# Graph attention on one core: scans that reach into neighbouring chunks, selections by comparison, and a bound on how far second-layer gathers run ahead

**Profiler page.** The page is one execution under the profiler, slowest core; times in us unless marked ns, Lnnn a source line. Parts: engine busy times, 40 slices in busy tenths (PEclk is TensorE's granted clock), DMA queues, the critical chain, the costliest instruction groups (busy, mean ns, idle before and its releaser), DMA issues. The chain is left out here.

```text
span 415.0 us, 5689 instructions
## 1 busy us (share of the span) xinstructions
PE 256.2 (62%) x1493; PEld 181.7 (44%) x1493; DVE 295.7 (71%) x807; ACT 177.9 (43%) x494; POOL 253.5 (61%) x360
## 2 busy tenths in 40 slices
PE   0316586742587685845976988768471864775770
PEld 0215364531365463533654755535251643553550
DVE  2999889998999989799998548500232477684881
ACT  5432355733455425642255232463441038182563
POOL 7569754558796878685678541115777777776000
PEclk9999895995688866895799789976575868595896
DMA  7959737743764575442452230002444455545001
GB/s 299 376 111 326 256 117 231 221 146 129 229 230 154 137 265 133 153 142 61 122 159 72 75 108 15 28 13 70 107 115 114 108 127 140 146 110 155 6 24 56
DMA packets 24517, 57.95 MB, mean 140 GB/s; under 512 B 6592, under 2 KB 14912, under 8 KB 22432
## 3 DMA queue, kind: packets, MB, share of 16 engines
q0 software_dynamic: 10032, 31.77, 28.0%
q1 hardware_dynamic: 14448, 25.77, 17.5%
HBM read 53.20 MB, written 4.33 MB: 139 GB/s over the span
## 5 line engine op out<-in xcount | busy, mean ns | idle before, releaser
L1014 POOL DMA_INDIRECT e_ring<-in_kv,e_col_i x78 | 78.3, 1003 | 39.9 <-issue 21.6
L1014 POOL DMA_INDIRECT e_ring<-table,e_col_i x78 | 74.5, 955 | 25.3 <-issue 22.9
L1390 PE MATMUL e_po<-e_weighted,e_sel_edges 128*128 128x264 f32 x158 | 49.2, 465 | 8.3 <-DVE e_weighted L1642 8.2
L1390 PEld LDWEIGHTS e_po<-e_weighted,e_sel_edges 128*128 128x128 f32 x158 | 35.6, 234 | 19.1 <-DVE e_weighted L1642 11.9
L1461 DVE MAX8 e_raw<-e_search 128x8 bf16<-128x256 bf16 (+1 forms) x88 | 41.5, 513 | 1.1
L1111 ACT ACTIVATE e_search<-e_search 128x2048 bf16<-128x2048 int32 x16 | 30.6, 1910 | 26.1 <-DVE e_raw L1461 17.7
L1334 PE MATMUL e_pq<-e_left,e_sel_rows 128*128 128x256 bf16 x156 | 35.0, 321 | 0.0
L1020 POOL TENSOR_SCALAR e_sel_rows<-e_search,e_half 128x384 bf16<-128x384 f32 (+4 forms) x17 | 30.9, 1825 | 0.6 <-ACT e_search L1139 0.4
L1642 DVE TENSOR_TENSOR e_weighted<-e_ring,e_pc 128x528 f32<-128x528 f32 (+1 forms) x42 | 26.8, 677 | 5.4 <-PE e_po L1390 4.1
L1390 PE MATMUL e_po<-e_left,e_search 128*128 128x264 f32 x84 | 27.6, 489 | 1.8 <-DVE e_left L1642 1.8
L1295 PE MATMUL e_pt<-e_identb,e_sel_rows 128*128 128x128 bf16 x156 | 19.9, 265 | 13.5 <-ACT e_search L1162 7.6
(11 more groups left out here) (213 smaller groups left out, 625.3 us busy)
## 6 DMA issues: line engine op xcount, KB each, us to landing
e_search<-in_adj SPq DMA_DIRECT2D x16, 1024.0 KB, 7.0
table<-e_hx SPq DMA_DIRECT2D x16, 136.0 KB, 2.1
e_ring<-in_kv SPq DMA_DIRECT2D x1, 2112.0 KB, 13.4
out<-e_prod SPq DMA_DIRECT2D x16, 128.0 KB, 2.3
e_ring<-in_kv,e_col_i POOLq DMA_INDIRECT x78, 3.9
e_ring<-table,e_col_i POOLq DMA_INDIRECT x78, 2.9
e_xres<-in_x SPq DMA_DIRECT2D x2, 512.0 KB, 7.3
e_xres<-in_x SPq DMA_DIRECT2D x3, 256.0 KB, 8.3
```

The costliest lines, as they stand in the source:

```text
L1014: nc.gpsimd.indirect_dma_start(out=rings[layer][:, q % RING[layer], :], out_offset=None, in_=kv if layer == 0 else table, in_offset=bass.I ...
L1390: last = nc.tensor.matmul(po[n % 2][:, 0:CV], selection(layer, q, 1)[:, 0, :], weighted[plan.weighed_into(b)][:, j * CV:(j + 1) * CV], sta ...
```

**Starting point.**

| what | us |
|---|---|
| median of three runs | 421.71 |
| profiled execution: its own time | 418.74 |
| its span in the profile | 415.0 |
| busy in the span: VectorE / TensorE / GpSimd / ScalarE | 295.7 / 256.2 / 253.5 / 177.9 |
| 0 to 235 us: busy VectorE / TensorE / GpSimd / ScalarE | 203.75 / 141.91 / 167.10 / 102.55 |
| 235 to 284.18 us (first second-layer gather): the same | 23.06 / 38.69 / 11.93 / 21.17 |
| 284.18 to 415 us: the same | 68.94 / 75.63 / 74.46 / 54.14 |
| second layer: selections copied out by ScalarE into `e_search` (16 of 512 columns) | 9.4 |
| span in which the chain of waits names the second layer's gathers on GpSimd | 12% |

**Task.**

```python
def _L0_gnn_ref(x1, x2, v, adj):      # attention over neighbours
    scores = einsum('hnd,hmd->hnm', q * SCALE, k)
    scores = where(adj > 0, scores, -9e15)
    out = einsum('hnm,hmd->hnd', softmax(scores, -1), vv)

def _L1_gnn_ref(x, adj, W_w, W_b, a): # graph attention, softmax over axis 1
    h = (x @ W_w.T + W_b).reshape(N, H, D)
    e = leaky_relu(s_src[:, None, :] + s_dst[None, :, :], 0.2)
    e = where(adj[:, :, None] == 0, -1e9, e)
    return elu(einsum('ijh,jhd->ihd', softmax(e, 1), h))

x = layernorm(x + _L0_gnn_ref(x, x2, v, adj))
x = layernorm(x + _L1_gnn_ref(x, adj, W_w, W_b, a))
```

**Change tried.** Five parts:

1. `select` (the comparison that makes `e_sel_rows`) goes from GpSimd to VectorE.
2. `carry` and `fix` are gone. The scores are transposed three times, from the chunk before, the chunk itself and the chunk after; the scans run over the chunk and `REACH` edges on either side (32; 128 for the group of node 0's tile). The penalties are wider, and only two kinds of flags are left of four.
3. In the second layer the selection of edges is no longer transposed and copied: `choose` compares, on VectorE, the row numbers 1 to 128 with the row of each edge (`row_of`), 78 times 128x128. The row number rides through the list as one more column (`width` is KEEP + 3).
4. A second-layer gather for chunk q waits until the weights are back of every group that ended ten or more chunks earlier (`behind`).
5. The scheduler's times and dependences follow.

```diff
+REACH = (32, 128, 32, 32, 32, 32, 32)
+RUN_ON = 10
+    def behind(self, q):
+        return sum(self.q0[g] + self.C[g] + RUN_ON <= q for g in range(len(GROUPS)))
 # gather, GpSimd
+                    if layer and plan.behind(q) > plan.behind(q - 1):
+                        pool.wait_ge(s("weight_turned"), NG + plan.behind(q))
 # select
-                    nc.gpsimd.tensor_scalar(sel_rows[:, q * P:(q + n) * P], far[:, i % 2, 0:n * P], half[:, k:k + 1], None, ALU.is_le)
+                    v.tensor_scalar(sel_rows[:, q * P:(q + n) * P], far[:, i % 2, 0:n * P], half[:, k:k + 1], None, ALU.is_le)
 # flags, GpSimd: four steps to two
-                    own.did(nc.gpsimd.tensor_scalar(to[2], rels, part_no[:], -BIG, ALU.is_le, ALU.mult))
-                    nc.gpsimd.tensor_scalar(to[3], ends, part_left[:], -BIG, ALU.is_gt, ALU.mult)
 # turn, PE
-                    nc.tensor.transpose(softmax[bank_of(n)][0:CH, 0:P], score[:, n % 2, 0:plan.C[g], :]..., ident[:])
+                    for j in range(3):
+                        last = nc.tensor.transpose(softmax[bank_of(n)][0:CH, j * P:(j + 1) * P], score[:, n % 2, j:j + plan.C[g], :]..., ident[:])
 # carry, PE
-                    nc.tensor.matmul(softmax[bank_of(n)][0:CH, P:P + 1], shift_up[0:CH, 0:CH], run[0:CH, 0, P - 1:P], start=True, stop=True)
-                    nc.tensor.matmul(softmax[bank_of(n)][0:CH, P + 1:P + 2], shift_down[0:CH, 0:CH], run[0:CH, 1, 0:1], start=True, stop=True)
 # scan, VectorE
-                    st.did(v.tensor_tensor_scan(run[0:CH, 0, :], pens[0:CH, g, 0:P], softmax[bank_of(n)][0:CH, 0:P], -BIG, ALU.add, ALU.max))
-                    v.tensor_tensor_scan(run[0:CH, 1, ::-1], pens[0:CH, g, P:2 * P][:, ::-1], run[0:CH, 0, ::-1], -BIG, ALU.add, ALU.max)
+                    st.did(v.tensor_tensor_scan(run[0:CH, 0:P + 2 * X], first, turned[0:CH, P - X:2 * P + X], -BIG, ALU.add, ALU.max))
+                    st.did(v.tensor_tensor_scan(to_end[:, ::-1], final[:, ::-1], to_end[:, ::-1], -BIG, ALU.add, ALU.max))
 # fix, VectorE
-                    st.did(v.scalar_tensor_tensor(out=top[0:CH, :], in0=pens[0:CH, g, 2 * P:3 * P], scalar=softmax[bank_of(n)][0:CH, P:P + 1], in1=run[0:CH, 1, :], op0=ALU.add, op1=ALU.max))
-                    st.did(v.scalar_tensor_tensor(out=top[0:CH, :], in0=pens[0:CH, g, 3 * P:4 * P], scalar=softmax[bank_of(n)][0:CH, P + 1:P + 2], in1=top[0:CH, :], op0=ALU.add, op1=ALU.max))
 # choose, VectorE, in place of turn_edges (PE) and copy_edges (ACT) in layer 1
-    for q, m in plan.quads_ahead:
-        put("PE", 0.1 * m + 0.15, 80, ("turn_edges", 1, q, m), ...)
-        put("ACT", 0.13 * m + 0.1, 80, ("copy_edges", 1, q, m), ...)
+    for q in range(NQ):
+        put("DVE", 0.14, 80, ("choose", q), ("find", NG - 1), last_rows(NK - 1), ("sums",) + where[len(where) // 2 - 1] if q >= PLACES_AHEAD else None)
+                    v.tensor_scalar(selection(1, q, 1)[:, 0, :], row_no[:], row_of[:, q:q + 1], None, ALU.is_equal)
```

More of the change, by code:

```diff
@@ L125, in __init__ @@
             self.quads[g] = quads
-        self.quads_ahead = [(q, min(4, self.n_chunks - q)) for q in range(0, self.n_chunks, 4)]
+        self.pens_at, at = [], 0
+        for x in REACH:
+            self.pens_at.append((at, at + P + 2 * x))
+            at += 2 * P + 3 * x
+        self.pens_width = at
+        self.pen_turns = [[(0, 1)] if 2 * P + 3 * x <= 512 else [(0,), (1,)] for x in REACH]
     def reporting(self, b):
@@ L240, in turned, with last_pens @@
     def turned(layer, q):
-        quads = plan.quads_ahead if layer else [quad for g in range(NG) for quad in plan.quads[g]]
-        return [("copy_edges", layer, a, m) for a, m in quads if a <= q < a + m][0]
+        if layer:
+            return ("choose", q)
+        return [("copy_edges", a, m) for g in range(NG) for a, m in plan.quads[g] if a <= q < a + m][0]
+    def last_pens(name, g):
+        return (name, g, len(plan.pen_turns[g]) - 1)
     def scored(b):
@@ L287, in gather_stages @@
             else:
-                after += [("store", NK - 1), ("weigh",) + where[len(where) // 2 - 1]]
+                after += [("store", NK - 1), ("weigh",) + where[len(where) // 2 - 1], ("back", 1, plan.behind(q) - 1) if plan.behind(q) else None]
             put("POOL", 1.25, 100 * layer + g, ("gather", layer, q), *after, lag=2.5)
@@ L310, in edge_stages @@
         for q, m in plan.quads[g] if layer == 0 else []:
-            put("PE", 0.1 * m + 0.15, rank + 0.5, ("turn_edges", 0, q, m), ("move", g), holds="pt")
+            put("PE", 0.1 * m + 0.15, rank + 0.5, ("turn_edges", q, m), ("move", g), holds="pt")
             before = ("sums",) + where[plan.batch_of[0, q + m - 1 - TURNED]] if q + m > TURNED else None
-            put("ACT", 0.13 * m + 0.1, rank + 0.5, ("copy_edges", 0, q, m), ("turn_edges", 0, q, m), before, frees="pt")
+            put("ACT", 0.13 * m + 0.1, rank + 0.5, ("copy_edges", q, m), ("turn_edges", q, m), before, frees="pt")
         one_before = bank_before(plan, n)
[L315 to L319, removed]
+        put("PE", 0.7, rank - 0.3, ("turn", layer, g), scores, one_before and ("weigh",) + where[one_before - 1], listed(NQ - 1) if n == NG - 1 else None)
+        put("DVE", 2.2 if g == BIG_GROUP else 1.5, rank - 0.3, ("scan", layer, g), ("turn", layer, g), last_pens("copy_pens", g), ("exp",) + divmod(n - 1, NG) if n else None)
+        put("ACT", 0.35, rank - 0.3, ("exp", layer, g), ("scan", layer, g), ("back",) + divmod(n - 1, NG) if n else None)
         put("PE", 0.5, rank - 0.3, ("back", layer, g), ("exp", layer, g))
@@ L872, in edge_pass, with edges_turned, pens_turned @@
                 u += 1
-        def edges_turned(layer, q):
-            return [turns_before[st] for st in turns_before if st[0] == "turn_edges" and st[1] == layer and st[2] <= q < st[2] + st[3]][0]
+        def edges_turned(q):
+            return [turns_before[st] for st in turns_before if st[0] == "turn_edges" and st[1] <= q < st[1] + st[2]][0]
+        def pens_turned(g):
+            return turns_before["turn_pens", g, len(plan.pen_turns[g]) - 1]
         def sel(q):
@@ L1145, in _ @@
                 elif stage[0] == "copy_pens":
-                    g = stage[1]
+                    g, i = stage[1:3]
                     CH = plan.C[g] * H
-                    act.wait_ge(s("edges_turned"), turns_before["turn_pens", g] + 1)
-                    nc.scalar.copy(pens[0:CH, g, :], pt[0:CH, :]).then_inc(s("turns_copied"), 1)
+                    n = pens_at(g, plan.pen_turns[g][i][-1])[1] - pens_at(g, plan.pen_turns[g][i][0])[0]
+                    at = pens_at(g, plan.pen_turns[g][i][0])[0]
+                    act.wait_ge(s("edges_turned"), turns_before["turn_pens", g, i] + 1)
+                    nc.scalar.copy(pens[0:CH, at:at + n], pt[0:CH, 0:n]).then_inc(s("turns_copied"), 1)
                 elif stage[0] == "copy_edges":
[L1151 to L1162, removed]
+                    _, q, m = stage
+                    act.wait_ge(s("edges_turned"), turns_before["turn_edges", q, m] + 1)
+                    if q + m > TURNED:
+                        act.wait_ge(s("sums_done"), plan.reports_by(plan.batch_of[0, q + m - 1 - TURNED]))
+                    nc.scalar.copy(selection(0, q, m).rearrange("p c r -> p (c r)"), pt[:, 0:m * P]).then_inc(s("turns_copied"), 1)
                 elif stage[0] == "copy_src":
@@ L1286, in _ @@
                     at_least(pe, "turns_copied", turns_before[stage])
-                    for i in range(4):
-                        last = nc.tensor.matmul(pt[0:CH, i * P:(i + 1) * P], flags[:, g % 2, i, 0:CH], identb[:], start=True, stop=True)
+                    at = 0
+                    for which in plan.pen_turns[g][i]:
+                        some = flags[:, g % 2, which, :]
+                        if which == 0:
+                            nc.tensor.matmul(pt[0:CH, at:at + X], some[:, 0:CH], identb[:, P - X:P], start=True, stop=True)
+                            at += X
+                        nc.tensor.matmul(pt[0:CH, at:at + P], some[:, H:H + CH], identb[:], start=True, stop=True)
+                        last = nc.tensor.matmul(pt[0:CH, at + P:at + P + X], some[:, 2 * H:2 * H + CH], identb[:, 0:X], start=True, stop=True)
+                        at += P + X
                     last.then_inc(s("edges_turned"), 1)
                 elif stage[0] == "turn_edges":
-                    _, layer, q, m = stage
+                    _, q, m = stage
                     pe.wait_ge(s("const_ready"), N_CONST)
@@ L1353, in _ @@
                         pe.wait_ge(s("list_read"), NG)
[L1354 to L1361 removed]
+                    for j in range(3):
+                        last = nc.tensor.transpose(softmax[bank_of(n)][0:CH, j * P:(j + 1) * P], score[:, n % 2, j:j + plan.C[g], :].rearrange("p c h -> p (c h)"), ident[:])
+                    last.then_inc(s("scores_turned"), 1)
                 elif stage[0] == "back":
@@ L1515, in _ @@
```

(21 more changed lines are left out.)

119 lines of the change are left out of this document (52 added, 67 removed).

**Predicted.** VectorE paces the list stage to about 235 us, TensorE and ScalarE work follows to 284, then GpSimd's gathers pace until some 30 us before the end. Savings of 1, 4 and 3 us make 8: 413 us, range 402 to 423.

**Outcome.** The edit saved 2.7% of the run time.

The changed kernel takes 409.2 us (median of 10 runs, 407.02 to 412.26), the kernel before 420.29 us (10 runs, 419.03 to 424.83). The ratio is 0.9728, 95% interval 0.9688 to 0.9767: 2.7% faster, 11.1 us. The forecast was 413 us.

What follows compares the result with a forecast made beforehand.

Steps and rivals of the forecast that it cites:

- The scans: Carry and two VectorE steps go, scans lengthen: 1 us a group, about 4 us in first stage, 3 us near end.
- The selection pieces: First stage: 17 pieces leave GpSimd, where they cost 30.9 us, for VectorE, at most 13 us, taken as 10.
- the 7 us: First stage: of roughly 10 us of VectorE rows swollen by GpSimd contention, 7 expected to go with the pieces.
- the two rows that the prediction read: VectorE beside GpSimd: four-element copy at 1004 ns, 128-element step at 1241 ns where its sibling takes about 0.37 us.
- The middle: 235 to 284 us: 78 transposes and 9.4 us of ScalarE copies vanish, comparisons run on half-idle VectorE; 4 us saved.
- its way to slower: Pieces cost 13 us, swollen rows stay, comparisons at 0.35 us hold up first scores: about 427 us; slower 0.14.
- The gate: Second layer: falls where weights have mostly come back already; no time booked for it.
- The gathers' rate: Second layer from 284 us: GpSimd's 78 gathers, one every 1.25 us, set the pace; rate untouched by the change.

**Why the prediction was right, and where its sum was not.**

**Main cause.** The kernel is faster because the maxima of the softmax groups no longer need the chain behind each scan: two one-column matmuls on TensorE and two 128-element VectorE steps that wait for them. With the wide scans as the only change, and the halved flags and the row number column that come with them, the kernel took 405.85 us (0.9624 of before), and with that chain put back behind them, its results unused, 414.95 us (0.9875). The chain is worth 9.1 us by the medians and 10.5 by the ratios. Its return also rebuilt the order of the other work, which no run holds fixed; with the pieces' move a rebuilt order made 1.6 us. The whole change took 409.2 us and not 405.85, because its third part, the comparisons, costs 4.6 us.

**The scans: right mechanism, too small.** The prediction had 1 us for each group, and counted 4 us in the list stage and 3 us near the end, 7 in all, after the cost of the wider scans. The sum over all 14 groups was there in the profile of before: 11.5 us busy and 6.9 us of VectorE waiting for the carry, against 4.0 us that the wider scans add. The runs showed 9.1 us for the chain, before the wider scans are taken off: 3.2 us in the list stage, where VectorE is the limit, 3.5 us in the middle, 2.0 us in the tail and 0.3 between. So the two stages that the prediction counted were about right or too high; the middle was the one to which it gave nothing for scans, though two first-layer groups end in it one behind the other.

**The selection pieces: sign wrong.** The prediction had 10 us of pieces against 7 us of VectorE rows that GpSimd no longer swells, a loss of 3 us. With the pieces alone moved the kernel took 414.02 us with the old order (0.9785) and 415.62 us with a rebuilt one (0.985): a gain of 6 to 9 us by the ratios. The pieces cost VectorE 9.3 us there and 8.6 us in the kernel after, near the estimate; the term that was mis-sized is the 7 us. 13.0 us of other VectorE time went, since its busy time over the whole span fell from 295.7 to 292.0 us. Of the two rows that the prediction read, the 72x128 step shrank (794 to 351 ns on average over its two), and the four-element copy did not (1004 and 1006 ns): it ran beside another GpSimd step. The rest was spread over a dozen other rows: 3.0 us on the sixteen 128x2048 products (1400 ns on average before, but 1217 ns in the median and 2655 at the longest), 1.9 us on a 128x192 comparison, 1.4 and 1.0 us on two single 128x256 steps with one input. Beside the wide scans the balance was near the predicted one: with 8.6 us of pieces moved to VectorE, its busy time rose from 287.2 to 288.1 us, so only 7.6 us went, and the move is worth little, 1.3 us (405.85 against 404.58; 2.0 by the ratios).

**The middle: wrong sign again.** The prediction had 4 us from the 78 transposes and the 9.4 us of ScalarE copies that vanish, since VectorE was half idle there. They lay in idle time: with transposes, copies and unused comparisons together the kernel took 409.14 us, with the comparisons alone 409.2. And the comparisons stand in front of work that the chain waits for: with the transposes put back in their place the kernel took 404.58 us. VectorE being half idle over a stage did not mean that it was idle when the chain came to it: the last group's first scan began 0.9 us after its scores behind eight comparisons, and its weighting 1.6 us after its weights behind eighteen. The prediction named this, at 0.35 us each, only as its way to slower. They took 0.21 us each of VectorE's busy time (a single row 0.28 to 0.29), where the scheduler had been told 0.14; told 0.29, and nothing else changed, the kernel took 404.87 us. The loss itself is plain, but 4.6 us is a loose size. With the pieces on GpSimd the comparisons and the gate cost 6.6 us (405.85 to 412.41), with profiles at one mean clock (0.796, 0.797); in the kernel after, the profiled executions with and without them, both at a low mean clock (0.741, 0.737), are 1.0 us apart. How much of the 4.6 us goes through TensorE's clock stays open.

**The gate: right.** It was given nothing and is worth nothing: without it the kernel took 408.08 us (0.9724 against 0.9728). The gathers' rate was called untouched, and it is, 97.0 us before and 98.1 us after from the first of the 78 to the last.

**The total.** The forecast was 413 us with 402 to 423; 409.2 came out. Added one after the other by medians, the parts are: the scans 14.4 us (420.29 to 405.85) where 7 were booked, the pieces and the gate beside them 1.3 us (to 404.58) where a loss of 3 was booked, the comparisons a loss of 4.6 us (to 409.2) where a gain of 4 was; by the ratios 15.8, 2.0 and -6.3 us. That the forecast came so near was luck in part: these errors, 7.4 and 4.3 us one way and 8.6 the other, largely cancel. Two of the three parts had the wrong sign. Of the scans' 14.4 us the chain is 9.1; about 2 lie outside the profile's span (own time over span 3.74 us before, 1.62 with the scans alone), which no row could have told.

**Left open.** What the 2 us outside the span are, and at least 3 us of the scans' gain that are in neither (14.4 less 9.1 less 2.1). The wider scans' own cost, 4.0 us of VectorE's busy time, is inside the 405.85 us as well, so what made up for it is open too; against this stands that the kernel before's median moved by 2.8 us between sets. The 2 us are gone in every kernel with the wide scans (1.6 to 2.0 us over the span), there in the two that only moved the pieces (3.62 and 3.84), and not tied to carry and fix, with which they stay away (1.71). The halved flags (GpSimd was busy 253.5 us before and 247.1 with the wide scans and the chain), the constants made at the start and the smaller number of instructions go with the scans and weren't separated. And the parts do not add up: the pieces' move is worth 6 to 9 us alone, 1 to 5 us beside the other parts.

**What to carry to other kernels.**

A short side trip to another engine in the middle of a chain costs its steps and its wait once for every repetition: sum the rows and their idle time over all repetitions, in every stage, before pricing its removal. Work that is moved into an engine's idle time is free only if it does not stand in front of the chain in that engine's fixed order; give a scheduler the measured duration, and look at what is queued ahead of the first instruction that waits for the chain. Moving elementwise work from GpSimd to VectorE can lower VectorE's own busy time, so sum what each of VectorE's rows takes over its quickest time before pricing such a move, and look which GpSimd instruction ran beside the long ones. Before a granted clock is used as a reason, look whether the matmuls of that stretch have the durations of that clock.

**What the runs showed of the hardware.**

**GpSimd work swells VectorE rows.** In the kernel before a 128x192 comparison with two inputs took 2.23 us on VectorE while GpSimd ran a 128x1024 step beside it, against 0.36 us at its quickest, and a 128x2048 bf16 product 2.65 us against 1.20 us. Rows with one input swell too: a four-element copy took 1.85 us beside a 128x1024 subtraction on GpSimd, where the seven copies of that line, of one to four elements, took 0.16 us in the median. The MAX8 rows, with one input, did not: 416 ns on average for 256 elements with the pieces on GpSimd and with them on VectorE, 681 and 682 ns for 512. With the 17 pieces on VectorE the sixteen 128x2048 products took 19.4 us instead of 22.4, but one kernel with the pieces on GpSimd (wide scans, chain put back) shows 19.9 us: which rows swell hangs on what stands beside them. The Trainium skill, page "GPSIMD Engine Reference", section 1 (Specifications), says that GpSimd's SBUF interfaces are shared with VectorE and that there is contention with VectorE instructions that have two SBUF inputs or run in a two-port mode. The two-input rows and the MAX8 rows agree; in which mode the copy ran no trace here shows.

**A granted clock of 1.00 can be no record at all.** From 20 to 40 us the profiles of six kernels read a granted TensorE clock of 0.56 or 0.57 on average, those of five, the kernel before among them, 1.00. It looks as if one idle stretch had left the clock at either level. Here are two windows of the kernel after, then of the one with the comparisons priced at 0.29 us (TensorE alone: us, busy, granted clock, DMA share, GB/s):

```profile
24.00:27.00 3.00, 0.00 (x0) 0.50 0.73 178
...
36.00:39.00 3.00, 2.62 (x11) 0.50 1.05 325
```

```profile
24.00:27.00 3.00, 0.00 (x0) 1.00 0.67 174
...
36.00:39.00 3.00, 2.62 (x10) 1.00 1.06 311
```

The matmuls say otherwise. The same eight, in the kernel after (first two rows, read as 0.50) and in the kernel before (last two, both read as 1.00):

```profile
36.95 3.89 PE L1329 MATMUL e_pj<-e_ring,e_mean_w 128*128 128x264 f32 x8 [0.38 <-ACT e_b_row L1182]
...
41.53 3.87 PE L1329 MATMUL e_pj<-e_ring,e_mean_w 128*128 128x264 f32 x8
```

```profile
36.39 3.89 PE L1312 MATMUL e_pj<-e_ring,e_mean_w 128*128 128x264 f32 x8 [0.38 <-ACT e_b_row L1172]
...
42.22 2.03 PE L1312 MATMUL e_pj<-e_ring,e_mean_w 128*128 128x264 f32 x8
```

They take 3.9 us at the lower level and 2.0 at the upper; with the comparisons priced at 0.29 us, too, they took 3.89 us at 36.53 us, where the profile reads 1.00. All profiles read 1.00 from the start of the span, even from 0 to 5 us, where TensorE has no instruction. So on both sides of the idle stretch the matmuls of these five kernels ran at the lower level as well (their four transposes near 20.7 us took 0.58 or 0.59 us), and 1.00 seems to stand there only because no clock had been recorded yet. What did differ is short: the same four transposes took 0.38 us in the kernel after, at 20.6 us, so it was at the upper level for a moment, and the five were not. For the mean granted clock this matters: 18 us read as 1.00 and run at 0.50 add 0.022 to the mean of a 403 us span (18 x 0.5 / 403, an estimate), over a third of the distance between the means of the kernel after (0.741) and of the one with the comparisons priced at 0.29 us (0.793).

With that reserve, the mean clock goes with the time in some kernels and not in others: four runs of the kernel with the transposes put back took 408.75 us at 0.737, 405.57 at 0.769, 403.59 at 0.797 and 403.11 at 0.794, but two runs of the kernel with only the pieces moved, at 0.802 both, took 415.81 and 410.6 us. The Trainium skill, page "TensorE: Matmul & The Clock Gate", Part 1, says that the gate takes only two values, half and full; the recorded windows, 0.50 and 1.00, and the two durations of the eight matmuls agree.

**Scans.** A forward scan over 192 elements from PSUM took 0.55 us, over 384 elements 0.95 us, where one over 128 took 0.41 us; a scan back over 160 took 0.49 us and over 256 elements 0.69 us. So 64 elements more cost 0.14 us in the forward scan, less than one separate step over 128 elements (0.35 us).
